# Graph attention with residual and layer norm: ending the first pass on GpSimd, a later bias add, another split of the flags

## What was changed

- The first pass's sums are ended by seven operations on GpSimd, issued as soon as the 8 banks are copied, with two steps left on VectorE: the reciprocal at unit 32 + 11 and the moments at unit 32 + 15. Before, VectorE did eight steps, one a unit from unit 32 + 4 on.
- The bias is added to the residual rows (`x_res`) on VectorE at unit 26 and not at unit 7. The load of `x_res` is issued where it was.
- In the second pass VectorE writes two of a unit's four flags in 20 of the 32 units (before: in 8), one in the others; ScalarE writes the rest.
- Two high halves (parts 10 and 11 of `vals`) are cast by ScalarE and no longer by a DMA of GpSimd.
- The last 3 units of the second pass (before: 2) are run block by block, and the groups of blocks at the end are 2, 3, 3 (before: 3, 3, 2).

```diff
-    EDGE = [1, 2]
+    EDGE = [1, 3]
-    CAST_FROM = 10
+    CAST_FROM = 12
-    BIAS_AT = 7
+    BIAS_AT = 26
-    FIRST_ENDS = 8
-    ENDS_AT = 4
+    FIRST_ENDS = 2
+    INVERT_AT = 11
+    MOMENTS_AT = 15
-    GROUPS = [(0, 3), (3, 3), (6, 2)]
+    GROUPS = [(0, 2), (2, 3), (5, 3)]
     def vector_pairs(k):
         if k < UNITS:
             return PAIRS[:1] if k > 4 and k % 2 else PAIRS[:2]
-        if k < UNITS + 12:
-            return PAIRS[:1]
-        return PAIRS[:2] if k % 5 in (0, 2) else PAIRS[:1]
+        if k < UNITS + 5 or k >= TOTAL - 3:
+            return PAIRS[:2]
+        return PAIRS[:1] if k % 2 else PAIRS[:2]
...
-            def end_first_pass(at):
...
+            def invert_first():
+                dve.wait_ge(pool_end, 5)
+                nc.vector.reciprocal(rden[:, :, :], totals(everything)[:, :, :, FO]).then_inc(first_end, 1)
+
+            def first_moments():
+                dve.wait_ge(pool_end, 7)
+                for b in range(BLKS):
+                    last = nc.vector.bn_stats(stats[:, b, 0, :], y[:, b, 0:HP * FO])
                 last.then_inc(first_end, 1)
...
-                if 0 <= k - UNITS - ENDS_AT < FIRST_ENDS:
-                    end_first_pass(k - UNITS - ENDS_AT)
+                if k == UNITS + INVERT_AT:
+                    invert_first()
+                if k == UNITS + MOMENTS_AT:
+                    first_moments()
...
-            for n in range(CAST_FROM, PARTS):
+            def cast_high_parts(n):
                 pool.wait_ge(f_ready, n)
                 pool.wait_ge(units_done, PART_UNIT[n - NV + 1])
                 tiles = PART_TILES[n]
                 pool.dma_start(vals[:, n % NV, 0, 0:tiles, :], factors(n, 0, tiles)).then_inc(hi_cast, 16)
+            total = totals(everything)
+            pool.wait_ge(sums_out, BLKS)
+            nc.gpsimd.tensor_tensor(raw[:, :, :, 0:PW], raw[:, :, :, 0:PW], raw[:, :, :, PW:2 * PW], ALU.add).then_inc(pool_end, 1)
+            pool.wait_ge(pool_end, 1)
+            nc.gpsimd.tensor_scalar(total, total, FLAG, None, ALU.mult).then_inc(pool_end, 1)
+            pool.wait_ge(pool_end, 2)
+            nc.gpsimd.tensor_tensor(total, total, masked(everything, 0), ALU.subtract).then_inc(pool_end, 1)
+            pool.wait_ge(weights_ready, 1)
+            pool.wait_ge(pool_end, 3)
+            nc.gpsimd.tensor_tensor(total, total, weights_of(everything, 0), ALU.mult).then_inc(pool_end, 1)
+            pool.wait_ge(pool_end, 4)
+            nc.gpsimd.tensor_tensor(total, total, masked(everything, 1), ALU.add).then_inc(pool_end, 1)
+            cast_high_parts(CAST_FROM)
+            pool.wait_ge(first_end, 1)
+            nc.gpsimd.tensor_tensor(first, total[:, :, :, 0:FO], rden[:, :, :].unsqueeze(3).to_broadcast([P, BLKS, HP, FO]),
+                                    ALU.mult).then_inc(pool_end, 1)
+            pool.wait_ge(res_biased, 1)
+            pool.wait_ge(pool_end, 6)
+            nc.gpsimd.tensor_tensor(y[:, :, 0:HP * FO], y[:, :, 0:HP * FO], x_res[:, :, 0:HP * FO], ALU.add).then_inc(pool_end, 1)
+
+            for n in range(CAST_FROM + 1, PARTS):
+                cast_high_parts(n)
```

More of the change, by code:

```diff
@@ L220, in gat_residual_layernorm @@
         first_end = sem("first_end")
+        pool_end = sem("pool_end")
         res_biased = sem("res_biased")
@@ L246, in weights_of @@
                     .to_broadcast([P, own.stop - own.start, HP, VW]))
+        everything = slice(0, BLKS)
+        first = y[:, :, 0:HP * FO].rearrange("p b (h v) -> p b h v", h=HP)
         def factors(n, t0, t1):
@@ L649, in compare_unit @@
                 compare(k, vector_pairs(k)).then_inc(compared, 1)
-            everything = slice(0, BLKS)
-            first = y[:, :, 0:HP * FO].rearrange("p b (h v) -> p b h v", h=HP)
-            def end_first_pass(at):
[L656 to L685, removed]
```

## The computation

```python
h_prime = (x @ weight.T).reshape(n, heads, f_out)
alpha_src = sum(h_prime * att_src, -1); alpha_dst = sum(h_prime * att_dst, -1)
C = alpha_src[None, :, :] + alpha_dst[:, None, :]
tau = adj.T[..., None] * exp(maximum(0.2 * C, C))
z = einsum('mnh,nhf->mhf', adj.T[..., None] * tau / tau.sum(1, keepdims=True), h_prime)
out = layernorm(x + z.reshape(n, heads * f_out) + bias)
```

## Baseline

| what | us |
| --- | --- |
| time, median of 3 runs (258.62 to 266.56) | 259.23 |
| time of the profiled execution | 257.85 |
| its span, slowest core (all cores 251.9 to 256.1) | 256.1 |
| PE busy / DVE busy / ACT busy / POOL busy | 211.2 / 207.6 / 206.0 / 26.7 |

### Profiler output for the unedited kernel

One profiled execution on the slowest core, in us unless ns is written; L12 is line 12 of the kernel. 1 busy time (PEld: TensorE's weight loads), 2 busy tenths in 40 slices (PEclk: granted clock), 3 DMA queues, 4 the chain that ended last, 5 costly groups with the idle time before them and its releaser, 6 DMA issues.

```text
span 256.1 us, 7394 instructions; the slowest of 8 cores (251.9 to 256.1 us)
## 1 busy us (share of the span) xinstructions
PE 211.2 (82%) x3301; PEld 203.4 (79%) x3301; DVE 207.6 (81%) x312; ACT 206.0 (80%) x247; POOL 26.7 (10%) x55
## 2 busy tenths in 40 slices
PE   8999796970009999999999998979799999999900
PEld 7588385970009999999999998979699999999900
DVE  3589999910069999999999739998999999994493
ACT  2589579970009999999999999999999999996321
POOL 2027685000000000000000000000000000000021
PEclk9999999996557999999999999999999999999985
DMA  6989999999999999999400202020202020200011
GB/s 122 276 286 63 75 84 83 100 97 100 98 86 88 86 87 81 83 86 83 45 3 0 45 4 45 3 42 3 39 9 46 3 42 7 41 3 3 3 31 51
DMA packets 9632, 16.20 MB, mean 63 GB/s; under 512 B 1024, under 2 KB 3328, under 8 KB 9600
## 3 DMA queue, kind: packets, MB, share of 16 engines
q0 software_dynamic: 5616, 10.28, 44.4%
q1 hardware_dynamic: 3840, 5.31, 8.0%
q10 hardware_dynamic: 144, 0.13, 0.1%
HBM read 38.47 MB, written 0.52 MB: 152 GB/s over the span
## 4 chain that ended last, share of the span: by engine, by line
ACT 36%; DMA 25%; PE 22%; DVE 9%; issue 4%; SPq 2%; POOL 1%; POOLq 0%; DVEq 0%
ACT mask L392 33%; PE ps L358 14%; DMA x_res<-in_x_own 13%; PE ps L354 7%; DMA adj_low<-in_adj 7%; DMA x_all<-in_xT 5%; SPq L257 2%; ACT vals L432 2%; DVE mask L521 2%; DVE mask L532 2%; ACT hp L443 1%; DVE vals L627 1%; DVE fbuf L638 1%; DVE hp L736 1%; POOL adj_low L837 0%
## 5 line engine op out<-in xcount | busy, mean ns | idle before, releaser
L358 PE MATMUL ps<-vals,mask 128*128 128x132 f16 x2048 | 181.5, 220 | 0.0
L392 ACT ACTIVATE mask<-d_bc,s_all 128x1024 fp8e4<-128x1024 f32 x166 | 175.1, 1166 | 0.0
L358 PEld LDWEIGHTS ps<-vals,mask 128*128 128x128 fp8e4 x2048 | 159.9, 97 | 0.0
L354 PE MATMUL ps<-vals,adj_low 128*128 128x132 f16 x512 | 91.4, 223 | 28.3 <-DVE mask L532 28.3
L354 PE MATMUL ps<-vals,x_all 128*128 128x132 f16 x512 | 89.6, 221 | 0.0
L354 PEld LDWEIGHTS ps<-vals,adj_low 128*128 128x128 fp8e4 x512 | 49.7, 97 | 29.6 <-DVE mask L532 27.5
L521 DVE TENSOR_SCALAR mask<-d_bc,neg_s 128x1024 fp8e4<-128x1024 f32 x90 | 65.3, 746 | 0.0
L354 PEld LDWEIGHTS ps<-vals,x_all 128*128 128x128 fp8e4 x512 | 49.2, 96 | 0.0
L532 DVE SCALAR_TENSOR_TENSOR mask<-mask,adj_low 128x1024 int32<-128x1024 int32 x32 | 39.0, 1219 | 6.9 <-ACT mask L392 6.8
L532 DVE SCALAR_TENSOR_TENSOR mask<-mask,x_all 128x1024 int32<-128x1024 int32 x32 | 39.0, 1220 | 3.5 <-ACT mask L392 3.5
L432 ACT CAST vals<-fbuf 128x1056 f16<-128x1056 f32 (+1 forms) x9 | 9.1, 1015 | 22.0 <-DVE fbuf L638 22.0
(11 more groups left out here) (87 smaller groups left out, 74.4 us busy)
## 6 DMA issues: line engine op xcount, KB each, us to landing
adj_low<-in_adj POOLq DMA_DIRECT2D x16, 256.0 KB, 27.9
x_all<-in_adj POOLq DMA_DIRECT2D x16, 256.0 KB, 66.3
x_all<-in_xT SPq DMA_DIRECT2D x6, 512.0 KB, 10.7
vals<-fbuf POOLq DMA_DIRECT2D x7, 264.0 KB, 2.9
x_all<-in_xT SPq DMA_DIRECT2D x4, 256.0 KB, 9.2
x_res<-in_x_own SPq DMA_DIRECT2D x1, 512.0 KB, 32.5
out<-y SPq DMA_DIRECT2D x2, 192.0 KB, 2.0
w_in<-in_weights ACTq DMA_DIRECT2D x1, 128.0 KB, 2.8
```

The costliest lines, as they stand in the source:

```text
L354: nc.tensor.matmul(ps[:, b, HP * 2 * PW:SETS * 2 * PW].rearrange("p (l h v) -> p l h v", l=2, h=HP), adj_unit(u)[:, j, m], v.rearrange("p ...
L358: last = nc.tensor.matmul(ps[:, b, h * 2 * PW:(h + 1) * 2 * PW].rearrange("p (l w) -> p l w", l=2), mask8[:, k % NMASK, h, j, m], v[:, :, ...
L392: return nc.scalar.activation(mask8[:, k % NMASK, h, j, :], d_bc[:, i * HP + h, :], ACT.Sign, bias=s_all[:, at:at + 1], saturate=False)
```

## Forecast, written ahead of the run

With the 20.5 us wait gone, matrix loads were to bind the first pass: 18 us gained there, 1 us in the second pass less GpSimd's slowing, nothing at the end. Sum 18 to 19 us, so 240.5 us, range 236 to 247 us.

## Timing with the edit

Change in run time: -5.4%.

The changed kernel takes 245.12 us (median of 4 runs, 244.79 to 246.78), the kernel before 259.23 us in the same comparison (258.62 to 260.51); the ratio is 0.946, with a 95% interval of 0.939 to 0.953. In some executions the cores of a die ran at a lower granted clock and up to 14 us longer; all times, ratios and core spans here leave these out, and where a profile holds such cores, its other cores are read.

A forecast was written before the change was run, and what follows sets the result against it.

The forecast's parts named there:

- The wait for the residual rows: First pass: VectorE stands 20.5 us at the bias add, idling TensorE; at unit 26 the rows have landed and the wait goes.
- The loads of the matrix take part of it back: First pass: becomes bound by the matrix loads, 3.1 to 3.5 us each against TensorE's 2.73 us a unit, ending near 130 us.
- 18 us at the end of the first pass: Evacuation of the first pass ends near 131 to 132 us and not at 149.6 us: 18 us gained.
- The forecast's own range for a load: First pass: an estimated 3.1 to 3.5 us for each load of the matrix; five had landed at 40.1 us.
- GpSimd's operations, left unsized: Second pass: what GpSimd's operations slow VectorE by is to come off the 1 us gain; no size given.
- The other parts of the change, which it put at 1 us: Second pass: moved flags, casts and first-pass ends leave ScalarE and VectorE needing 84 to 90 us; 1 us gained.
- The sum: Whole kernel: 18 to 19 us gained, giving 240.5 us; chance 0.93 for faster by over 2%.
- the end, for which nothing was counted: Groups of blocks at the end, after the second pass: no gain counted.
- 0.63 us for a compare: Second pass: VectorE takes on 12 compares of 0.63 us each, as ScalarE gives up 12 flags of 1.04 us.
- The forecast's way to no gain: Load-starved TensorE at half clock, GpSimd holding up VectorE, reciprocal waiting; stays at 256 us; chance within 2% 0.05.
- The reciprocal's wait at unit 43: Second pass, part of the way to no gain: the reciprocal on VectorE waits at unit 43; no size given.

## Review

### Why the prediction was right, and where its size was off

**The wait for the residual rows, right.** The forecast's main term was that VectorE stands 20.5 us at the bias add, that TensorE and ScalarE stand with it, and that the wait goes when the add moves to unit 26. This is the main cause of the outcome: with the bias move alone in the old kernel the time went from 258.74 to 244.0 us, a ratio of 0.9435 (0.941 to 0.946), the same within the intervals as the whole change's 0.946 (0.939 to 0.953, 245.12 us); with all the rest of the change and the bias add left at unit 7, VectorE waited 19.8 us again and the time was 255.2 us. From 52.7 to 72.7 us TensorE was busy 3.5 us and ScalarE 3.2 us; now it is 19.2 and 20.0 us. In the changed kernel the rows land at 74.4 us (issued at 40.5 us, 33.9 us in flight), and the add runs at 114.4 us.

**The loads of the matrix take part of it back, right in kind.** The forecast said that the first pass would then be bound by these loads. VectorE now waits 9.3 us for them in ten pieces, none of which existed before, because the loads had run ahead while everything stood. 20.5 us less 9.3 us is 11.2 us, close to the 12.0 us by which the first pass's copies ended earlier on that core. In the kernel before the first pass's copies began 18 us behind the landing of the last load (medians over the cores: 126.0 and 144.2 us), in the changed kernel 3.7 us behind it (127.8 and 131.5 us). With the load of the residual rows moved behind the matrix, the last load landed about 3 us earlier than in kernels on the same chip that load the rows first (123.3 against 126.2 and 126.5 us), and the copies began 2.5 to 3.2 us earlier. So the loads do bind.

**18 us at the end of the first pass, too much.** This is the step that failed in size: the forecast had the last load land near 125 us, where the DMA share falls, and the copies end at 131 to 132 us. The copies on the profiled core ended at 137.5 us, so 12.0 us were gained there and not 18. Most of the miss is the landing itself: the last load landed at 130.0 us, 5 us later than forecast. The share of the DMA engines shows when most of them have finished, and a pack waits for the last part of its load: between 128 and 130 us the share was 0.08, and the load had not landed. In the kernel before it was 126.6 us, not 125. The forecast's own range for a load, 3.1 to 3.5 us from 40.1 us on, gives 124 to 135 us for the 27 loads left; they took 3.3 us each. Why they were slower than the 3.2 us of before was not settled.

The rest, about 1 us, is VectorE's work. The forecast left some 6.5 us from the last load to the end of the copies, and it took 7.5. VectorE's timeline shows what stands in order there:

```profile
125.14 1.23 DVE L537 SCALAR_TENSOR_TENSOR mask<-mask,x_all 128x1024 int32<-128x1024 int32 x1
126.28 1.41 DVE L526 TENSOR_SCALAR mask<-d_bc,neg_s 128x1024 fp8e4<-128x1024 f32 x2
127.63 1.22 DVE L537 SCALAR_TENSOR_TENSOR mask<-mask,x_all 128x1024 int32<-128x1024 int32 x1
128.78 1.41 DVE L526 TENSOR_SCALAR mask<-d_bc,neg_s 128x1024 fp8e4<-128x1024 f32 x2
130.10 1.25 DVE L632 TENSOR_TENSOR vals<-fbuf,vals 128x1056 f16<-128x1056 f32 x1
131.27 1.25 DVE L643 TENSOR_TENSOR fbuf<-hp,e 128x1056 f32<-128x1056 f32 x1
132.44 1.22 DVE L537 SCALAR_TENSOR_TENSOR mask<-mask,x_all 128x1024 int32<-128x1024 int32 x1
```

The pack at 125.14 us is the last that a load held up. Behind it VectorE has 7.3 us of packs, flags for the second pass and the next part of the values without a pause, while the last two loads land, and the first pass's last pack starts at 132.44 us, 2.4 us behind its load. The new split makes it a little worse, since VectorE now writes two flags, not one, of units 32 and 33 ahead of that pack: by the median over the cores the last pack starts 2.4 us behind the last load, and 1.7 us with the bias move alone, which keeps the old split.

**GpSimd's operations, left unsized.** The forecast took 1 us as won in the second pass, "less what GpSimd's operations slow VectorE by", and gave that no number. On the profiled core they added 6.1 us to VectorE's operations between 137 and 150 us; TensorE waited 5.7 us for packs and then ran at the lower clock for 6.8 us (a granted clock of 0.66 over 150 to 160 us). The second pass became 0.6 us longer by the median over cores (92.05 to 92.63 us), not 1 us shorter. With these sums ended by VectorE again the kernel took 240.3 us (240.25 to 241.36), its second pass 89.8 us: the term that the forecast left without a number was 2.8 us. The other parts of the change, which it put at 1 us, took 2.2 us off the second pass (92.06 us with the bias move alone), and so hid most of it. The Trainium skill (SBUF — State Buffer, "Who interferes with whom") says that GpSimd shares a pair of ports with VectorE, that VectorE needs it in its two-port modes or with two inputs in SBUF, and that the second to come is blocked until the first has finished. The trace agrees in the main: a flag that began 0.9 us after a GpSimd add of 3.83 us took 3.50 us and ended 0.55 us behind it. A pack, with two inputs in SBUF, that began in the middle of a GpSimd operation nevertheless took its usual 1.21 us.

This also explains, as far as the runs go, why the rest of the change is worth 2.6 us while the old wait stands (255.2 us with the bias add left at unit 7) and shows no gain once it is gone. With the wait, the loads are long done at the end of the first pass, TensorE waited 3.4 us for packs at the switch between the passes, and the second pass took 90.5 us in spite of GpSimd's operations, 0.7 us more than the 89.8 us of the kernel without them. Without the wait VectorE comes to the switch late, TensorE waited 5.7 us, and GpSimd's operations cost the 2.8 us. That its lead is what covers the blocking was not tried by itself.

**The sum.** Forecast 18 to 19 us, measured 14.1 us by the medians (259.23 to 245.12 us). By medians over the cores of the profiles the first pass's copies begin 12.7 us earlier, the second pass loses 0.6 us, and the end, for which nothing was counted, gains 0.5 us. So the 245.12 us lies near the upper end of the range of 236 to 247 us: the wait was right, two terms of the sum were too kind, and the width of the range covered them. Taking out GpSimd's operations brought the ratio to 0.934, and loading the residual rows last as well brought 0.930, with intervals that overlap (0.927 to 0.940, 0.926 to 0.934). Loading the rows last put the bias add, 1.2 us of VectorE's time, into the second pass, which took 1.1 us more both with GpSimd's operations and without them; so part of the 3 us won in the first pass is spent again.

One smaller reading was short: the forecast took 0.63 us for a compare, half of a piece of 1.25 us in the chain, but a pair takes 1.41 us in the changed kernel's timeline of VectorE, 0.70 us each.

The forecast's way to no gain had three parts. The reciprocal's wait at unit 43 did not come. The clock fell, but behind GpSimd's operations and for 6.8 us on the profiled core, not because the loads starved TensorE: it was 1.00 up to 150 us. VectorE was held up, for 6.1 us.

### What to carry to other kernels

An instruction that waits for data no one needs yet holds up all behind it in its engine's order: look for the one long wait first, and put the consumer where its data has long landed. When a long stall goes, do not book it whole: list what had run ahead during the stall, loads above all, and add the work that the waiting engine has in line behind the last load. Take the end of a load from its own landing and not from where the DMA share falls: here the two were 5 us apart. Work handed to an idle GpSimd is not free for VectorE: here it cost 0.7 us of the second pass where VectorE had a lead, and 2.8 us where it had none.

### What the runs showed of the hardware

- While GpSimd worked on 128 x 1584 and 128 x 528 float32 values, VectorE's flags, float32 products and subtractions took longer: 4.53 us in place of 1.41 for two flags, 2.27 in place of 1.25 for a product.
- GpSimd's add of 128 x 1584 took 3.83 us in the changed kernel, where a pack of VectorE ran as it began, and 3.00 us with the bias add left at unit 7, where VectorE stood idle for most of it; the same add on VectorE took 1.81 us.
- The 512 KB of residual rows took 33.9 us to land beside the matrix's loads and 3.8 us behind them. Only some 3 us of first pass were had by moving them.
- The last load of the matrix landed at 130.0 us, while the share of the DMA engines had fallen to 0.54 at 124 to 126 us and to 0.08 at 128 to 130 us.
